# Row maxima transposed into four column quarters, the context's bound on VectorE, the constant rows by DMA, and a new order of the work

**Profile.** The page is one execution under the profiler, slowest core; times in us unless marked ns, Lnnn a source line. Parts: engine busy times, 40 slices in busy tenths (PEclk is TensorE's granted clock), DMA queues, the critical chain, the costliest instruction groups (busy, mean ns, idle before and its releaser), DMA issues.

```text
span 291.5 us, 5002 instructions
## 1 busy us (share of the span) xinstructions
PE 270.3 (93%) x1635; PEld 130.9 (45%) x1660; DVE 212.1 (73%) x666; ACT 193.4 (66%) x314; POOL 52.9 (18%) x74
## 2 busy tenths in 40 slices
PE   6389999988899999999999999999999999999793
PEld 6127468522363342446243256434334424347381
DVE  3629777799595588777879788689666988259581
ACT  3590498877698778958958485887674858841331
POOL 3941344572001521201007001000000000000000
PEclk9779999995899999999999999999999999999999
DMA  6999951243764400540800000260000000000000
GB/s 182 420 410 434 404 129 25 71 65 99 309 144 99 65 0 3 207 190 20 144 1 2 0 0 3 53 109 3 36 1 2 0 0 2 37 3 0 36 2 36
DMA packets 7611, 27.32 MB, mean 94 GB/s; under 512 B 1338, under 2 KB 3898, under 8 KB 5922
## 3 DMA queue, kind: packets, MB, share of 16 engines
q1 hardware_dynamic: 7154, 21.30, 24.5%
q0 software_dynamic: 288, 5.70, 5.0%
q10 hardware_dynamic: 144, 0.00, 0.0%
HBM read 23.59 MB, written 3.41 MB: 93 GB/s over the span
## 4 chain that ended last, share of the span: by engine, by line
PE 82%; ACT 6%; issue 3%; DVE 3%; POOL 3%; DMA 2%; ACTq 0%; SPq 0%; DVEq 0%; POOLq 0%
PE bank L730 11%; PE bank L743 11%; PE bank L707 10%; PE bank L732 8%; PE bank L784 6%; PE bank L650 5%; PE bank L640 5%; PE bank L766 4%; PE bank L715 3%; PE bank L801 3%; POOL big L524 3%; PE bank L686 2%; PE bank L676 2%; PE bank L582 2%; ACT kst L853 2%
## 5 line engine op out<-in xcount | busy, mean ns | idle before, releaser
L1148 DVE CUSTOM_DVE_ANT_0 junk<-bank,maskb 128x512 bf16<-128x512 f32 x128 | 86.8, 687 | 20.5 <-PE bank L707 19.5
L929 ACT ACTIVATE big<-bank 128x512 f32<-128x512 f32 x128 | 75.4, 595 | 30.0 <-PE bank L732 22.7
L707 PE MATMUL bank<-kst,qst 96*128 96x512 bf16 x128 | 50.6, 398 | 1.7 <-DVE mx L1148 0.6
L730 PE MATMUL bank<-qst,kst 99*128 99x512 bf16 x128 | 50.0, 390 | 1.9 <-ACT big L929 1.2
L732 PE MATMUL bank<-ident_b,maskb 128*128 128x512 bf16 x108 | 41.8, 387 | 0.0
L743 PE MATMUL bank<-big,vp 128*32 128x512 f32 x256 | 33.7, 604 | 1.0
L707 PEld LDWEIGHTS bank<-kst,qst 96*128 96x128 bf16 x128 | 12.8, 101 | 29.7 <-issue 20.4
L562 POOL TENSOR_SCALAR stage_w<-stage_w,wscale 128x1376 f32<-128x1376 f32 (+1 forms) x12 | 18.2, 1529 | 31.3 <-DVE wscale L1274 31.3
L912 ACT ACTIVATE qst<-bank 3x512 bf16<-3x512 f32 x32 | 18.9, 590 | 7.4 <-PE bank L715 6.8
L784 PE MATMUL bank<-ternary,hqT 128*128 128x512 bf16 (+1 forms) x96 | 21.1, 357 | 0.7 <-ACT hqT L946 0.7
L730 PEld LDWEIGHTS bank<-qst,kst 99*128 99x128 bf16 x128 | 12.6, 99 | 17.9 <-ACT big L929 4.4
(11 more groups left out here) (163 smaller groups left out, 409.5 us busy)
## 6 DMA issues: line engine op xcount, KB each, us to landing
stage_w<-in_w_down POOLq DMA_DIRECT2D x1, 2816.0 KB, 9.6
stage_w<-in_w_gate SPq DMA_DIRECT2D x1, 2752.0 KB, 22.6
stage_w<-in_w_up POOLq DMA_DIRECT2D x1, 2752.0 KB, 10.2
qst<-q_parts SPq DMA_DIRECT2D x18, 128.0 KB, 5.1
big<-in_ctxT SPq DMA_DIRECT2D x2, 1024.0 KB, 14.2
q_parts<-parts SPq DMA_DIRECT2D x12, 128.0 KB
x<-in_x SPq DMA_DIRECT2D x4, 256.0 KB, 12.3
big<-in_ctx SPq DMA_DIRECT2D x4, 256.0 KB, 5.3
```

Source lines behind the costliest of these rows:

```text
L707: mm(o[:, :], qst[0:KS, tile % 2, g * HG + hh, :], kst[0:KS, tb(tile)[0], g, :], start=True, stop=True).then_inc(fill(stage), 1)
L730: mm(o[:, :], kst[0:KM, b, g, s * P:(s + 1) * P], qst[0:KM, tile % 2, g * HG:(g + 1) * HG, :], start=True, stop=False)
L929: fn(pt[:, c % 4, s, :], o[:, :], ACT.Exp).then_inc(drain(stage), 1)
L1148: v.tensor_tensor_reduce(junk[:, j % 2, :], o[:, :], maskb[:, tb(c // NG)[1], :], 1.0, HIDE, ALU.add, ALU.max, mx[:, c % 3, 0, hh:hh + 1]) ...
```

**Timings so far.**

| what | value |
|---|---|
| time before, median of 2 runs | 294.92 us (293.98 to 295.85) |
| the profiled execution, its own time | 293.3 us |
| its span | 291.5 us |
| PE busy | 270.3 us (93%) |
| DVE busy | 212.1 us (73%) |
| ACT busy | 193.4 us (66%) |
| POOL busy | 52.9 us (18%) |
| chain that ended last: PE | 82% |
| chain: ACT, issue, DVE, POOL, DMA | 6%, 3%, 3%, 3%, 2% |

**Task.**

```python
def fake_quant(x, scale, zp):
    q = jnp.clip(jnp.round(x / s + z), 0.0, 255.0)
    return (q - z) * s
...
x = x + tanh(g_xattn[0]) * matmul(fake_quant(layernorm(x)), fake_quant(ctx))
x = x + tanh(g_ffn[0]) * L0_ffn(layernorm(x))        # base linear + Fourier adapters
x = x + tanh(g_xattn[1]) * L1_xattn(layernorm(x), ctx, ctx, mask)
x = x + tanh(g_ffn[1]) * L1_ffn(layernorm(x))        # ternary weights, 8-bit activations, relu2 gate
...
# L1_xattn: 32 heads of 16, 8 key groups, 512 keys
scores = jnp.einsum('bghnd,bgsd->bghns', query, key) / D_HEAD ** 0.5
scores = jnp.where(mask, scores, jnp.finfo(scores.dtype).min)
attention = jax.nn.softmax(scores, axis=-1)
out = jnp.einsum('bghns,bgsd->bghnd', attention, value)
```

**Modification.** Five things are done at once. The lower and upper bound of the first context's quantisation moves from POOL to DVE. The rows of -1 are written by two DMAs from a small tile of -1 that POOL sets, instead of by four ACT copies. The four transposes of a chunk's maxima write partitions 0, 32, 64 and 96 of a bank, 128 columns each, instead of partitions 96 to 98 of four column ranges, and ACT copies them with four operations instead of one. Three blocks of ten warming matmuls are added. The order of the stages is another in the preparation and in what is filled in.

```diff
-    ("scalars",), ("xstats", 0), ("ln0", 0, 1), ("warm", 0, 1, 60), ("ln0", 0, 2), ("adapters",), ("ln0", 0, 3),
-    ("ln0", 0, 4), ("cquant", 0), ("ln0", 0, 5), ("ln0q", 0), ("kones", 1, 1), ("kones", 1, 0), ("vt",), ("pick",),
-    ("q1T", 0), ("csum", 0), ("r", 0), ("p", 0), ("v", 0, 0), ("ln1", 0, 0), ("warm", 0, 0, 42), ("xstats", 1),
...
+    ("scalars",), ("warm", 0, 1, 60), ("xstats", 0), ("warm", 0, 4, 10), ("ln0", 0, 1), ("ln0", 0, 2), ("ln0", 0, 3),
+    ("cquant", 0), ("ln0", 0, 4), ("ln0", 0, 5), ("ln0q", 0), ("adapters",), ("csum", 0), ("q1T", 0), ("r", 0),
+    ("p", 0), ("ln1", 0, 0), ("ln1", 0, 1), ("ln1", 0, 2), ("ln1", 0, 3), ("xstats", 1), ("xstats", 2),
...
 FILL = {
-    123: [("f2T", 1, 0)], 124: [("f2T", 1, 1)], 126: [("y2", 1, 0), ("ln3", 2, 1)],
-    130: [("ln3", 2, 6), ("y2", 1, 1)], 132: [("aT", 3, 0)], 134: [("y2", 1, 2), ("y2up", 1)], 135: [("f1T", 2)],
-    137: [("ffactors", 2), ("gu", 2, 0, 0)], 153: [("gu", 2, 0, 1)], 155: [("gu", 2, 1, 0)], 156: [("hidden", 2, 0)],
...
+    145: [("ln3", 2, 1)], 165: [("ln3", 2, 2), ("ln3", 2, 3)], 201: [("y2", 1, 0)], 215: [("y2", 1, 1)],
+    250: [("ln3", 2, 4)], 261: [("ln3", 2, 5)], 265: [("ln3", 2, 6)], 283: [("y2", 1, 2)], 285: [("y2up", 1)],
+    313: [("f1T", 2)], 333: [("oT", 7)], 335: [("gu", 2, 0, 0)], 340: [("gu", 2, 0, 1)], 377: [("gu", 2, 1, 0)],
...
+        minus = junk[0:KM - KS, 0:1, :]
...
+            sp.wait_ge(minus_ready, 1)
+            for b in range(B):
+                sp.dma_start(kst[KS:KM, b, :, :], minus.broadcast_to([KM - KS, NG, SK])).then_inc(kones_ready, 16)
             sp.dma_start(stage_w[:, 0:WFF[0][1]], WFF[0][0]).then_inc(ld_ffn[0], 16)
...
+            nc.gpsimd.memset(minus, -1.0).then_inc(minus_ready, 1)
...
-                elif kind == "cquant" and stage[1] == 0:
-
-                    for k in range(KT):
-                        pool.wait_ge(ctx_scaled, k + 1)
-                        nc.gpsimd.tensor_scalar(ctx_n[:, 0, k, :], ctx_n[:, 0, k, :], 255.0, ROUND, ALU.min,
-                                                ALU.add).then_inc(ctx_rounded, 1)
...
                     for hh in range(HG):
-                        i = mm(o[KS:KM, hh * P:(hh + 1) * P], mx_top[:, c % 3, :, hh], ident_b[:, 0, :], start=True, stop=True)
+                        i = mm(o[32 * hh:32 * hh + 3, 0:P], mx_top[:, c % 3, :, hh], ident_b[:, 0, :], start=True, stop=True)
                     i.then_inc(fill(stage), 1)
...
-                        if c % (NG // 2) == 0 and tile % (SQ // P) == 0:
-                            pe.wait_ge(kones_ready, KONES.index(("kones", b, g // (NG // 2))) + 1)
                         if c == 0:
+                            pe.wait_ge(kones_ready, 16 * B)
...
-                elif kind == "kones":
-
-                    g = slice(stage[2] * NG // 2, (stage[2] + 1) * NG // 2)
-                    act.wait_ge(ones_ready, 1)
-                    fn(kst[KS:KM, t, g, :].rearrange("p g n -> p (g n)"), ones_b[KS:KM, 0:1].broadcast_to([KM - KS, NG // 2 * SK]),
-                       ACT.Copy, scale=-1.0).then_inc(kones_ready, 1)
...
-                    fn(qst[KS:KM, c // NG % 2, c % NG * HG:(c % NG + 1) * HG, :],
-                       o[KS:KM, :].rearrange("p (h n) -> p h n", h=HG), ACT.Copy).then_inc(drain(stage), 1)
+                    for hh in range(HG):
+                        i = fn(qst[KS:KM, c // NG % 2, c % NG * HG + hh, :], o[32 * hh:32 * hh + 3, 0:P], ACT.Copy)
+                    i.then_inc(drain(stage), 1)
...
-                elif kind == "cquant" and t:
+                elif kind == "cquant":
...
+                    elif j == 0:
+                        dve.wait_ge(kones_ready, 16 * B)
```

More of the change, by code:

```diff
@@ L76 @@
 PREPARATION = [
-    ("scalars",), ("xstats", 0), ("ln0", 0, 1), ("warm", 0, 1, 60), ("ln0", 0, 2), ("adapters",), ("ln0", 0, 3),
[9 rows of a table removed]
-    ("fsum", 0), ("fscale", 0), ("hT", 0, 2), ("fround", 0, 0), ("v", 1, 3), ("fround", 0, 1), ("ln1", 1, 0),
-    ("ln1", 1, 1), ("cquant", 1), ("ln1", 1, 2), ("ln0", 3, 5), ("q", 0, 0), ("ln1", 1, 3), ("k", 1, 1),
-    ("fclamp", 0, 0), ("fclamp", 0, 1), ("ln1", 1, 4), ("ln1", 1, 5), ("qsplit", 0), ("bias", 1), ("q", 0, 1),
[3 rows of a table removed]
-    ("fround", 0, 3), ("qpick", 0, 1), ("p", 2), ("fternary", 0, 1), ("fclamp", 0, 3), ("ln2", 1, 2),
+    ("scalars",), ("warm", 0, 1, 60), ("xstats", 0), ("warm", 0, 4, 10), ("ln0", 0, 1), ("ln0", 0, 2), ("ln0", 0, 3),
[11 rows of a table added]
@@ L94 @@
+    ("fternary", 0, 0), ("fternary", 0, 1), ("ln1", 1, 5), ("q", 0, 0), ("fclamp", 0, 2), ("q1T", 2), ("qsplit", 0),
[5 rows of a table added]
 ]
 FILL = {
-    1: [("fternary", 0, 2)], 2: [("kones", 0, 1)], 5: [("q1T", 3)], 7: [("vcopy", 0), ("vcopy", 1)],
[4 rows of a table removed]
-    25: [("hT", 2, 1)], 26: [("y0", 2, 0), ("fabs", 1, 2), ("fabs", 1, 3)], 27: [("fsum", 1)],
-    28: [("fscale", 1), ("fround", 1, 0)], 30: [("y0", 2, 1), ("fround", 1, 1)],
-    31: [("y0", 2, 2), ("fclamp", 1, 0)], 33: [("fclamp", 1, 1)], 34: [("y0", 2, 3)], 35: [("fround", 1, 2)],
@@ L105 @@
-    38: [("oT", 0), ("fround", 1, 3)], 40: [("fternary", 1, 0)], 41: [("y0up", 2), ("ln2", 2, 0)],
-    42: [("fternary", 1, 1), ("fclamp", 1, 2), ("fclamp", 1, 3), ("fternary", 1, 2)],
[42 rows of a table removed]
[4 rows of a table added]
+    26: [("p", 3), ("fabs", 1, 0)], 27: [("bias", 2), ("fabs", 1, 1)], 28: [("hT", 2, 1)],
+    30: [("fabs", 1, 2), ("y0", 2, 0), ("y0", 2, 1), ("fabs", 1, 3), ("y0", 2, 2), ("y0", 2, 3)],
+    32: [("y0up", 2), ("fsum", 1)], 38: [("fscale", 1), ("fround", 1, 0)],
+    39: [("ln2", 2, 0), ("fclamp", 1, 0), ("fround", 1, 1), ("fclamp", 1, 1)], 40: [("fternary", 1, 0)],
@@ new lines @@
+    42: [("ln2", 2, 1), ("fround", 1, 2)], 43: [("fternary", 1, 1)], 44: [("oT", 0)], 45: [("fround", 1, 3)],
[11 rows of a table added]
+    70: [("fscale", 2), ("hidden", 0, 0), ("fround", 2, 0)], 73: [("fround", 2, 1), ("gu", 0, 1, 0)],
+    74: [("fround", 2, 2), ("ln2", 3, 2)], 75: [("ln2", 3, 3)], 76: [("ln2", 3, 4)],
+    77: [("ffactors", 0), ("ln2", 3, 5)], 78: [("gu", 0, 1, 1), ("oT", 3)],
+    80: [("hT", 3, 2), ("gu", 0, 2, 0), ("fclamp", 2, 0)], 81: [("fclamp", 2, 1), ("hidden", 0, 1)],
[4 rows of a table added]
+    99: [("fclamp", 2, 3)], 104: [("fternary", 2, 1), ("fternary", 2, 2)], 105: [("fq", 0, 2), ("fq", 0, 3)],
[11 rows of a table added]
@@ L149 @@
+    385: [("ffactors", 2)], 389: [("hidden", 2, 0)], 397: [("gu", 2, 1, 1)], 417: [("hidden", 2, 1)],
[11 rows of a table added]
 }
@@ L339, in gated_blocks_kernel @@
         vones_ready = sem("vones_ready")
+        minus_ready = sem("minus_ready")
         kones_ready = sem("kones_ready")
@@ L417, in gated_blocks_kernel @@
         LN_H = [s for s in SCHEDULE if s[0] in ("ln1", "ln2") and s[2] == LN_PARTS - 1]
-        KONES = [s for s in SCHEDULE if s[0] == "kones"]
         SPLITS = [s for s in SCHEDULE if s[0] in ("ksplit", "qsplit")]
```

**Estimate beforehand.** The prediction took PE, 98 to 99% busy from 75 to 250 us, as the chain; 294.9 - 6 (start) + 1.7 (warming blocks) - 6 (attention) gave 284.6 us, with 0 for the tail. It forecast 285 us, range 278 to 292.

**Outcome.** New time over old: 1.013, so slower.

The changed kernel takes 296.93 us (median of 11 runs, 296.52 to 298.86); the kernel before took 293.21 us (10 runs) beside it. The ratio is 1.013 with a 95% interval of 1.0102 to 1.0159: it is 3.7 us slower, where 285 us was forecast. The profiled execution took 297.16 us, with a span of 295.3 us and a mean granted clock of 0.983.

What follows compares the result with a forecast made beforehand.

Steps and rivals of the forecast that it cites:

- The gain on PE: Attention: four column quarters cut a set of transposes from 0.52 to 0.27 us, 8 us of PE over 32 sets.
- The cost on ACT: Attention: four copies cost 1.05 us a set, 15 us more; ACT near 93% where 84%, half the gain there lost.
- The other way that the prediction named: ACT releases second scores late, tail waits longer, start's gain eaten: 295 us; chances 0.26 within 2%, 0.04 slower.
- The start: Before 21 us: bounds to DVE and kones copies off the chain, up to 10 us, counted as 6 us gain.
- The tail: After attention: it gets work that was filler before, counted as 0.
- its term for the quarters: Attention: 8 us of PE saved, less what ACT's four copies take, counted as 6 us gain.
- a cost of 1.7 us: Three more warm blocks of ten: 30 matmuls at 56 ns add 1.7 us.

**Why the prediction was wrong.**

**The main cause.** The four column quarters were meant to free PE, and they did: a set of four transposes, one set for each of the 32 chunks (a chunk is four heads of one tile of rows), holds PE for 0.16 us instead of 0.32 us, 5.1 us over 32 sets. But the copies of the four results are four operations on ACT that take 1.10 us where one of 512 columns took 0.59 us, 16.3 us over the kernel, and PE's next transposed scores wait for the last of them. Where there is little other work this sets the pace: such a chunk takes 3.73 us, of which ACT is at work for 3.45 us, and 3.22 us with one copy. PE was idle for 10.2 us between 75 and 250 us instead of 3.1 us. With the transposes and the copy as before, and all the rest of the change left in, the kernel took 290.71 us instead of 296.93 us; by the ratios to the kernel before, 1.013 and 0.9887, taking the quarters with their copies out gives 2.4%. That is more than the whole loss of 1.3%. It is the reading of four different quarters that costs: with all four results in one quarter and still four copies the set took 0.73 us and the kernel 292.13 us, although its transposes were as slow as before.

**The gain on PE was mis-sized.** The prediction put it at 0.25 us a set, from 0.52 us to 0.27 us, 8 us in all. The 0.52 us was read at 73.65 us, where the granted clock was 0.50, the 1.2 GHz level (66 to 74 us); at a clock of 1.00 a set took 0.32 us. The gain is 0.16 us a set, 5.1 us in all. (PE was 94% busy between 75 and 100 us and not 98 to 99%, a smaller slip.) That quarters run side by side was right: the Trainium skill says in "TensorEngine Tiling (Array Packing)", section "Tiling Modes", that different tiles can load weights and multiply in parallel, and the trace agrees with 0.16 us against 0.32 us.

**The cost on ACT was sized right and judged wrong; this is the step that failed.** It was put at 1.05 us a set, about 15 us; it measured 1.10 us. But the prediction said that ACT, 84% busy up to 125 us, would be near 93% there, that half of the gain there would be lost, and that the rest of the gain would stand: 6 us. Measured, the term is a loss: about 7 us by the two ratios, 6.2 us in attention of the profiled executions.

A busy share over 25 us hides that ACT is nearly full in one chunk and has slack in the next: in the changed kernel with one copy it was at work for 2.98 of the 3.22 us from 194.34 us, and for 3.70 of the 6.30 us from 184.20 us. Laid side by side with and without the quarters, 7 of the 31 steps from chunk to chunk are longer by all of the 0.51 us, 10 more are longer by 0.24 to 0.81 us, and only in the other 14 does PE's saving, 0.05 to 0.16 us, arrive. Nor does the loss end at 125 us: of PE's 10.2 us of idle time 5.8 us lie after it, where the new order had put other work of ACT (22.66 us busy between 200 and 225 us, 15.56 us before). With the quarters and their copies alone in the old order the kernel took 298.01 us, 1.3% more than before; attention from the first transposed scores to the last PV product grew from 187.1 to 189.7 us in the profiled executions. In the new order it is 183.8 us with the quarters and 177.6 us without.

**The other way that the prediction named came true.** It was that ACT releases the second scores late and the tail waits longer, with 295 us. Both happened. The lateness is not one of the moment at which the copies are asked for: with the transposes and copies placed one step earlier the kernel stayed at a ratio of 1.013, and the 6.7 us of waits for the copies became 6.0 us of waits for the exponentials.

**The start did not give 6 us.** It was to come from two operations that leave the chain: the bound of the context at 255 with its rounding, moved to DVE (the lower bound is ACT's before and after), and the copies that wrote the rows of -1. The first tile's product (line 625) did begin at 14.63 us instead of 20.63 us. But with the same operations in the old order it began at 19.11 us, so they give 1.5 us; the rest comes from a product of 6.5 us (line 591) that stood ahead of it and now stands behind it, work that PE still has to do. The preparation thus gained little: the block of 42 warming matmuls behind it began at 21.64 us instead of 22.38 us. The rows of x for the next tiles landed only at 20.7 us in the changed kernel, and DVE took their statistics before it went on with the first tile. Later the new order runs the second tile behind: its product is copied by ACT at 43.2 us instead of 37.9 us, and the second context is scaled at 54.1 us instead of 46.4 us. The first transposed scores came 3.0 us later (72.6 us) instead of 4.3 us earlier. With the same operations in the old order they came at 68.3 us, and all four kernels of the new order have 72.2 to 72.6 us, so the loss at the start goes with the order. Which stage of the order makes it was not tried.

**The tail was counted as 0 and is 4.1 us.** In the new order the down projection of the second tile and the gate of the third stand behind attention, not in it, so 38.9 us follow the last PV product instead of 34.8 us. It is the order alone: all three kernels of the old order with other operations have 34.8 us there, and the changed kernel with one copy has 38.8 us. The same move shortens attention, so the new order was not bad in sum: with one copy it goes with a time 1.1% below that of before, 3.3 us. The prediction without its term for the quarters says 6 - 1.7 = 4.3 us of gain, which is near, but by luck: it wanted the gain at the start, and there the kernel with one copy lost 2.7 us.

**A gain that was not in the prediction.** In the profiled execution before, the granted clock fell from 1.00 to 0.50 at 65 us and was 0.50 from 66 to 74 us; from 61 to 65 us PE had been busy for 3.18 of 4 us. In the changed kernel it was busy for 3.91 of these 4 us, and the clock stayed at 1.00. From 68.7 to 74.5 us all four kernels of the old order show 0.50 and all four of the new order 1.00. The prediction had the three blocks of ten warming matmuls only as a cost of 1.7 us. Two of them run at 44.2 and 74.4 us for 0.72 us each, not between 61 and 66 us; whether they or the order kept the clock up was not run.

**What stays open.** The share of the order and that of the bound and the rows of -1 were not run apart from each other with one copy. With the quarters in, the old order was faster (ratio 1.0013 against 1.013). The quarters with their copies cost 2.6 us of attention in the old order and 6.2 us in the new, and 3 steps from chunk to chunk grew by 0.5 us or more in the old order, 8 in the new: the new order has more chunks in which ACT has no slack. The transposed scores alternate between two banks in all these kernels; how much of the 3.73 us would go with a third was not tried. Why ACT doesn't overlap copies that read different quarters, the traces don't show.

**What to carry to other kernels.**

A saving on the engine that is busy 98% can still lose if it is paid for on an engine that has no slack in some chunks: read the pace of one repeated step (here 3.22 us from one set of transposes to the next), not the busy share of 25 us. Take the duration of an operation from a stretch with the clock of the stretch where it is to be saved. And when results are spread over partition quarters for PE, price how they are read back: four short reads of four quarters cost ACT nearly twice what one long read of one quarter costs.

**What the runs showed of the hardware.**

Four ACT copies of 3 x 128 in a row take 0.73 to 0.75 us when all read the same partition quarter of a bank, whether the output lies in the same quarter (253 ns each) or in another (248 ns each): they start about (0.73 - 0.25) / 3 = 0.16 us apart and overlap by nearly 0.09 us. When they read four different quarters the set takes 1.10 us, with 267 ns each: they start (1.10 - 0.27) / 3 = 0.28 us apart and don't overlap.

The Trainium skill states in "ScalarE: Activation LUTs", section "What ACT_TABLE_LOAD costs", that back-to-back ACTIVATEs overlap by about 93 ns. The runs agree with it for copies that read one quarter, and disagree for copies that read one quarter after another; there the measurement decides.

Four transposes with an output of three partitions hold PE for 0.32 us when they write the same quarter and for 0.16 us when they write four, at a granted clock of 1.00.
